# Empty slots from a constant, residual and bias work at other steps, ScalarE normalises twelve tiles

**Profiler page.** How to read it: one execution, slowest core, us unless ns; L and a number is a source line. 1 busy time by engine, 2 the same in 40 slices (tenths; PEclk the granted TensorE clock), 3 DMA queues, 4 the chain that set the end, 5 groups by cost and what they waited for, 6 DMA issues and landing times.

```text
span 549.4 us, 11432 instructions
## 1 busy us (share of the span) xinstructions
PE 454.2 (83%) x4031; PEld 345.1 (63%) x4032; DVE 278.2 (51%) x669; ACT 214.8 (39%) x350; POOL 118.6 (22%) x132
## 2 busy tenths in 40 slices
PE   2735789789999799999899885769779979989991
PEld 2525666658777658777668663556457767667761
DVE  7774371554513244523354537767574365256354
ACT  5510114334388244488244450501414513632530
POOL 4007771002211202211202230027102210210220
PEclk9955657999999999999999997855999999999997
DMA  5998995401122301123300160397741540560005
GB/s 165 160 93 206 372 160 123 130 8 38 48 91 79 91 6 37 52 87 78 89 16 23 65 188 2 100 209 211 218 98 45 175 102 6 156 142 11 18 16 158
DMA packets 74295, 55.87 MB, mean 102 GB/s; under 512 B 15085, under 2 KB 65656, under 8 KB 74248
## 3 DMA queue, kind: packets, MB, share of 16 engines
q1 hardware_dynamic: 70728, 47.95, 36.7%
q0 software_dynamic: 3520, 7.27, 4.7%
HBM read 32.98 MB, written 21.87 MB: 100 GB/s over the span
## 4 chain that ended last, share of the span: by engine, by line
PE 67%; DVE 14%; DMA 6%; SPq 4%; issue 4%; ACT 3%; POOL 1%; DVEq 0%; ACTq 0%; POOLq 0%
PE S L821 21%; PE M L821 10%; PE HB L1078 10%; PE XY L821 9%; PE AT L1088 5%; DVE vm L1506 3%; PE HB L1081 2%; SPq L515 2%; DMA ytr<-ytok 2%; DVE cn L1506 2%; DMA qd<-trr 1%; PE XY L1070 1%; SPq L504 1%; DMA ytok<-tr 1%; PE S L825 1%
## 5 line engine op out<-in xcount | busy, mean ns | idle before, releaser
L644 POOL DMA_INDIRECT ytok<-tr x62 | 59.4, 957 | 321.4 <-DVE tr L1521 321.4
L821 PE MATMUL S<-cb 128*128 128x320 bf16 (+2 forms) x448 | 111.0, 301 | 16.7 <-DMA qst<-qd 5.9
L821 PE MATMUL S<-kst,qst 96*128 96x160 f32 (+2 forms) x384 | 84.5, 339 | 0.0
L1480 DVE TENSOR_REDUCE mx<-S 128x4 f32<-128x640 f32 x64 | 52.7, 824 | 51.3 <-PE S L821 51.3
L821 PEld LDWEIGHTS S<-cb 128*128 128x128 bf16 x448 | 39.7, 105 | 51.0 <-issue 24.1
L821 PEld LDWEIGHTS S<-kst,qst 96*128 96x128 f32 x384 | 65.5, 225 | 3.6
L1078 PE MATMUL HB<-wt,tr 128*128 x124 | 66.1, 615 | 1.8 <-ACT tr L757 1.0
L821 PE MATMUL XY<-wt,ah 128*128 x496 | 66.4, 277 | 0.1
L821 PE MATMUL S<-qst,kst 98*128 98x320 f32 (+1 forms) x192 | 66.4, 433 | 0.0
L821 PEld LDWEIGHTS XY<-wt,ah 128*128 128x128 f32 x496 | 60.2, 192 | 1.8 <-issue 1.4
L821 PE MATMUL M<-pt,vm 128*32 128x160 f32 (+2 forms) x768 | 47.2, 319 | 16.9 <-DVE base L1437 10.0
(11 more groups left out here) (237 smaller groups left out, 618.0 us busy)
## 6 DMA issues: line engine op xcount, KB each, us to landing
qst<-qd SPq DMA_DIRECT2D x24, 256.0 KB
wt<-in_L_ffn_W SPq DMA_DIRECT2D x16, 256.0 KB
wt<-in_L_ffn_w SPq DMA_DIRECT2D x16, 256.0 KB
tr<-xbuf SPq DMA_DIRECT2D x62, 65.0 KB, 2.3
kst<-kd SPq DMA_DIRECT2D x24, 128.0 KB
qst<-qd SPq DMA_DIRECT2D x96, 32.0 KB
ytr<-ytok SPq DMA_DIRECT2D x12, 256.0 KB, 4.5
xbuf<-trr SPq DMA_DIRECT2D x1, 2496.0 KB, 19.3
```

Source lines behind the costliest of these rows:

```text
L644: pool.indirect_dma_start(ytok[n], bass.IndirectOffsetOnAxis(ap=xrow[:, k, P:P + 1].bitcast(I32), axis=0), ys[:, t % YSLOT, :], None).then ...
L821: return mm_(o, w, x, start=start, stop=stop, skip_group_check=True)
L1480: V.tensor_reduce(mx[:, b, 2 * u:2 * u + 2, :].rearrange("p x t -> p t x"), S[:, b2:b2 + 2, 0:2 * KW].rearrange("p t (x k) -> p t x k", x= ...
```

**Old kernel.**

| what | value |
|---|---|
| time, median of 3 runs | 554.31 us (553.5 to 556.64) |
| the profiled execution: time, span | 551.28 us, 549.4 us |
| busy: PE, VectorE, ScalarE, GpSimd | 454.2, 278.2, 214.8, 118.6 us |
| chain that ended last: PE, VectorE, DMA | 67%, 14%, 6% |
| clock granted to PE, in tenths, slices 0 to 7 (13.7 us each) | 9 9 5 5 6 5 7 9 |
| from issue to landing: `xbuf<-trr` (2496 KB), `xbuf<-in_c_dump` (39 KB) | 19.3 us, 25.3 us |
| ScalarE, one 128x128 activation at L748, mean | 458 ns |

**Computes.**

```python
xn = _layernorm(x)
x = x + attn0(xn) + ffn0(xn)      # attn0: 16 heads, a window of 32 keys on each side
xn = _layernorm(x)                # ffn0: top 2 of 8 experts, gelu, plus the gated xn itself
x = x + attn1(xn) + ffn1(xn)      # attn1: 8 heads, causal, 2 latent key heads
                                  # ffn1: top 1 of 8 experts, relu
```

**Patch.**

- The constant holds whole rows of empty slots, and each layer's buffer is filled by one transfer from it, each of 128 partitions a run of whole rows; before, zeros went from SBUF and the two last columns from a constant of two columns.
- The residual's steps run three steps earlier (`residual(i - 1)`), and the split of the expert biases too, in both layers.
- With `EARLY_BY` at 3, VectorE adds the last expert rows and takes the statistics of the 12 EARLY tiles one step later.
- VectorE makes only the inverse root and the product of it with the negated mean; ScalarE normalises the 12 tiles from them, and the transposes of these tiles wait on ScalarE's semaphore.

```diff
-EARLY_BY = 4
+EARLY_BY = 3
...
-    dump = np.zeros((P * TILES[0], 2), np.int32)
-    dump[:, 0] = 2 * TOK + np.arange(P * TILES[0])
+    dump = np.zeros((P * TILES[0], ROW), np.int32)
+    dump[:, P] = 2 * TOK + np.arange(P * TILES[0])
...
             def empty_slots(n):
 
-                nt = TILES[n]
-                sp.dma_start(xbuf[n][:, 0:P].rearrange("(t p) c -> p t c", p=P),
-                             zeros.unsqueeze(1).broadcast_to([P, nt, P])).then_inc(s.zstore, 16)
-                sp.dma_start(xbuf[n][:, P:].bitcast(I32), d['c_dump'][0:nt * P, :]).then_inc(s.zstore, 16)
+                whole = lambda t: t.rearrange("(a b) c -> a (b c)", a=P)
+                sp.dma_start(whole(xbuf[n].bitcast(I32)), whole(d['c_dump'][0:TILES[n] * P, :])).then_inc(s.zstore, 16)
...
-                pool.wait_ge(s.zstore, 32 * (n + 1))
+                pool.wait_ge(s.zstore, 16 * (n + 1))
...
                     sqrt_sd(2, EARLY)
+                    act.wait_ge(s.ln_inv, 1)
+                    for t in range(EARLY.start, EARLY.stop):
+                        x_ = act.activation(xs[1][0][:, t, 0:P], base3[:, t, :], ACT.Identity, scale=ln[:, 4, t:t + 1], bias=ln[:, 3, t:t + 1])
+                        if t % 4 == 3:
+                            x_.then_inc(s.xn_early, 1)
                     act.wait_ge(L[0].w2_done, all_tiles(0))
                     split_hi(1, range(3))
...
-                    pe.wait_ge(s.xn_done, (0, 8)[k] + q + 1)
+                    if k == 0 or q == 3:
+                        pe.wait_ge(s.xn_done, (q + 1, 9)[k])
+                    else:
+                        pe.wait_ge(s.xn_early, q + 1)
...
                 if 0 <= t < NT:
+                    if t == 0:
+                        settled()
                     do(V.scalar_tensor_tensor(base3[:, t, :], xn3[:, t, :], gsum[:, t:t + 1], base3[:, t, :], ALU.mult, ALU.add))
...
                             if n == 0:
-                                residual(i - 4)
-                            if i == len(spread) - 8:
+                                residual(i - 1)
+                            if i == len(spread) - 11:
                                 split_biases(n)
...
                         if early:
-                            norm_rows(2, base3, xs[1][0][:, :, 0:P], EARLY)
+                            inverse_root(2, EARLY)
+                            V.scalar_tensor_tensor(ln[:, 3, EARLY], mv[:, EARLY, 0], -1.0, ln[:, 4, EARLY], ALU.mult, ALU.mult).then_inc(s.ln_inv, 1)
                         attend(spread[-1])
```

More of the change, by code:

```diff
@@ L372, in build @@
         L = [layer_sems(0), layer_sems(1)]
+        s.ln_inv, s.xn_early = sem("ln_inverse"), sem("xn_early")
         s.made_ps, s.made_hi, s.made_lo, s.vt_ps, s.vt_sb, s.v_ps, s.v_sb, s.max_sb = (
@@ L569, in layer @@
                                     all_scattered(sp, n)
-                                    sp.wait_ge(s.zstore, 64)
+                                    sp.wait_ge(s.zstore, 32)
                                     for x in plan.pop((0, 0)):
```

**Outcome.** The kernel now needs 3.0% less time.

The changed kernel takes 537.3 us (median of 4 runs, 535.21 to 539.71) against 553.9 us (4 runs, 552.23 to 556.64): a ratio of 0.9697, 95% interval 0.9633 to 0.9761, or 16.6 us less. The profiled execution took 535.69 us, its span is 533.9 us.

A forecast was written before the change was run, and what follows sets the result against it. TensorE was taken to set most of the span, the change acting where it waits. Terms 5.3 + 2.4 + 1.4 + 2.4 + 3 = 14.5 us, cut to 12, gave 542 us, range 535 to 549.

The forecast's parts named there:

- The start: First layer's start: one whole-row copy lands by about 28 us; first maximum 5.3 us earlier, the 2.42 us weight wait goes.
- What in the old fill held the queue: Start: the store of two narrow columns, 8 bytes a row, holds the store queue for 9.13 us, queries and keys behind it.
- The strongest way to the other side: Copy holds stores until about 38 us, ScalarE's 5.5 us delays transposes beyond the early context's gain: about 557 us; slower 0.04.
- Residual and bias split three steps earlier: Chain around the first exponential: earlier residual add frees about 1.4 us; bias split moved into idle VectorE time, 2.4 us.
- Between the layers: Contexts run beside statistics one step later; ScalarE's twelve tiles, 0.46 us each, 5.5 us, then bound the stretch; gain 3 us.
- The cut from 14.5 to 12 us: Whole kernel: some of the 14.5 us sum should return as waits on the scatter or expert weights, so 12 taken.

**Why the prediction was right, and where it missed.**

The kernel became 16.6 us faster, from 553.9 to 537.3 us; the forecast was 542 us in a range of 535 to 549, from a sum of 14.5 us cut to 12. The main cause is the fill of the empty slots, now one copy of long runs, which no longer holds up the stores of keys and queries behind it: with the two old stores put back alone the kernel took 544.5 us (7.2 us more), and the fill alone, put into the kernel before, took it from 552.5 to 543.2 us.

**The start, forecast 7.7 us: right in size.** It was forecast that one copy of whole rows lands by 28 us, that VectorE's v copies then bound the first maxima, and that the wait for the second layer's weights goes. The copy landed at 21.7 us (issued at 11.38, 10.3 us to landing), the first maximum came at 42.41 straight behind the v copies, the 2.42 us wait went, and the turn of the first maxima came 8.1 us earlier, of which 0.7 us stood before the fill was issued.

**What in the old fill held the queue: named too narrowly.** The forecast gave the hold to the store of 8-byte columns. With whole rows and no narrow store, but in runs of 520 bytes, the fill still landed 21.9 us after its issue, at 33.3; the old narrow store landed at 37.2. So of the 15.5 us between 37.2 and 21.7, doing without the narrow store gives 3.9 and the runs of 20 KB give 11.6, some of it because the stores of keys and queries, issued from 23.66 on, ran beside the short runs. With the short runs the kernel took 541.5 us, 4.2 more than the changed kernel (their intervals against before, 0.9728 to 0.987 and 0.9633 to 0.9761, overlap; the traces tell them apart, with the turn of the first maxima at 61.77 against 55.44).

**The strongest way to the other side: it did not come.** It was that the copy, since it reads and writes HBM, might still hold the stores until 38 us, and that ScalarE's tiles might delay the transposes. The copy was the fastest form of the fill, landed at 21.7, and the copies of keys and queries into the stacks began at 27.49.

**Residual and bias split three steps earlier, forecast 1.4 and 2.4 us: right, a little less.** ScalarE's first exponential started 2.2 us after TensorE began the scores (81.94 to 84.10) because it waited for the residual's last add; it now starts 1.0 us after (73.92 to 74.94). From the first exponential to the last contexts of that pair it is 16.65 us in place of 18.60, about 2 us less. With both at their old steps alone this stretch was 18.9 us again, and the kernel took 540.4 us, 3.1 more (its interval against before, 0.97 to 0.9864, overlaps the changed kernel's).

**Between the layers, forecast 3 us: the step that missed, 5.5 us measured.** One half of the mechanism was right: the add that frees M, the buffer of TensorE's contexts, goes ahead of the row statistics, and the contexts run beside them, off the path. The failed step is that ScalarE's twelve tiles, 5.5 us, would then bound the stretch. They took 4.73 us (0.39 us each), and TensorE's output product and transposes ran beside them: the third group of transposes began at 328.88, one step of 0.85 us behind the second, as ScalarE's last tile ended at 328.74. The chain that ended last runs here through VectorE's adds, statistics, inverse root and normalisation, and then TensorE's product and transposes; neither the contexts nor ScalarE's tiles are in it. It was close: the last tile was ready 0.14 us before that group began, with TensorE at half its clock (0.50 from 326 to 330 us). The whole 5.5 us needs both parts. With the statistics at their old step the kernel took 542.4 us, 5.1 more: VectorE, freed of the tiles, waited 6.11 us for the contexts, and nothing of the 5.5 us was left. With the tiles on VectorE it took 540.7 us, 3.4 more (0.9751 to 0.9891, a slight overlap): their 3.17 us stood ahead of the normalisation, and 2.5 us were left.

**The cut from 14.5 to 12 us: not needed.** No gain came back as waits on the scatter or the expert weights: the last contexts of the first pair ran 11.1 us earlier, and so did the last pair's first normalisation, 221 us later. What came back, 0.9 us in the second layer, is of another kind: TensorE's granted clock over its first pair was 0.71 of full (348 to 388 us) against 0.78 before (364 to 405 us). Why the clock rose later there stays open. In the traces, the steps add up to 15.5 us: 0.7 before the fill, 7.4 at the start, 1.0 at the exponential, 2.0 at the bias split, 5.5 between the layers, less 1.1 behind that. The forecast was 4.7 us too high: the 2.5 us missed between the layers and the 2.5 us of the cut go that way. One thing was luck: naming the old fill's cause too narrowly cost nothing, since the new copy does away with the narrow store and the short runs at once.

**What to carry to other kernels.**

A transfer off the critical path still costs what queues behind it: look at the issue time of the next transfer of the same queue, and fill large buffers with long contiguous runs, even if the constant in HBM becomes 65 times larger. Ask of each engine's small work whether it stands between a result and the wait that another engine has on it, and put it where that engine idles anyway. Freeing an engine paid here only once what it waits for next came earlier too, so try two such moves together before either is dropped.

**What the runs showed of the hardware.**

The time of a 2.5 MB copy from HBM to HBM depended on the length of its runs: 10.3 us from issue to landing with 20 KB, 21.9 us with 520 bytes. The stores that came behind do not explain it: before the first of them, from 11.4 to 23.6 us, the queues had moved 1.49 MB with the short runs (122 GB/s), and 2.63 MB from 11.4 to 21.7 us with the long ones (256 GB/s). A store that came behind the short runs held its issuing engine for 2.54 us; behind the two old stores it was 7.35 us, behind the long runs 0.41 us. The Trainium skill, "DMA: Bandwidth & Descriptors", section Specifications, gives 512 bytes as the least transfer for line rate; the runs of 520 bytes, just above it, took twice as long as long ones here, and the measurement decides.

Twelve activations of 128x128 in a row, with a scale and a bias per partition, took 4.73 us, 394 ns each; the row of the page that the forecast used, from PSUM and one at a time, has 458 ns. By the Trainium skill, "ScalarE: Activation LUTs", section "What ACT_TABLE_LOAD costs", such an operation back to back takes 386 ns (an estimate from its figures: 186 + 0.833 x 128 + 2 x 93 - 93); the trace agrees.

In these two traces TensorE's granted clock had fallen where TensorE had just idled. These are rows of a table by stretch (start and end, length, busy time and count of each engine, granted clock, DMA share, GB/s), first of the kernel before, then of the changed kernel:

```profile
334.00:338.00 4.00, 4.00 (x64) 3.02 (x68) 3.83 (x17) 0.00 (x0) 0.00 (x0) 0.52 0.00 0
```

```profile
314.00:322.00 8.00, 7.27 (x148) 6.04 (x146) 6.75 (x29) 4.23 (x6) 1.23 (x1) 1.00 0.07 16
...
326.00:334.00 8.00, 6.12 (x25) 4.89 (x25) 6.28 (x25) 6.21 (x15) 0.00 (x0) 0.74 0.02 6
```

Before, 6.16 us of idling stood ahead of the contexts, and they began at about half of full speed (0.52, the 1.2 GHz level). After, the contexts run at full speed (2.4 GHz), but 4.89 us of idling stand ahead of the output product; from 326 to 330 us the granted clock is 0.50, and the groups of transposes come 0.85 us apart in place of 0.43. From the second normalisation on to the turn of v the changed kernel gains nothing more: 24.2 us against 24.0.
